# Graph attention with residual and layer norm on 8 cores: ScalarE makes nine of chunk 0's masks, h is made while x lands, more direct sums, an immediate threshold and a growing lead

## The chip, the cores and the metric

The kernel runs on the 8 cores of one Trainium2 chip. Every core has its own program and its own 1024 rows of the result; the cores exchange nothing. The metric is the device time of the slowest core in microseconds (us), the median of several executions. The engines of a core are TensorE (PE), VectorE (DVE), ScalarE (ACT), GpSimd (POOL) and SyncE (SP); each runs its own queue of instructions in order, and semaphores order the queues among each other.

## The reference

One graph-attention layer over 8192 nodes of 128 features, followed by a residual and a layer norm:

```python
h = x @ W                                            # 8192 x 128
e = leaky_relu((h @ a_src)[:, None] + (h @ a_dst)[None, :], 0.2)
valid = (adj > 0) & (h.sum(axis=1) != 0)[None, :]    # 8192 x 8192, int32 adj
att = where(valid, softmax(where(valid, e, -1e9), axis=1), 0)
L = valid.sum(axis=1)
attention = where(att >= 1e-4, att, 0) * L[:, None]  # 0 where the row's top is not above 1e-4
x = layernorm(x + elu(h + attention @ h))
```

## The kernel before, in words

A core holds the attention matrix turned: the 8192 neighbours lie on the partitions in 64 tiles of 128 (NT = 64), its own 1024 rows lie along the free axis, in three chunks c of 384, 384 and 256 rows (WIDTHS). For every chunk there are two passes over the 64 tiles.

**Pass one, the statistics.** For tile j the adjacency, cast to bf16 by its transfer, is made into a mask of 0 and 1 (`masks`, L700, in place, one instruction for a unit of 4 tiles in chunk 0 and of 8 tiles in chunks 1 and 2). Then `weights` (L800) forms the unnormalised weight `max(rho, b_j) * mask` of the tile, on DVE, or, for the tiles of POOLED, with two instructions on POOL (L523, L527). ACT turns each weight tile into a branch indicator (`branches`, L604, a Sigmoid with a steep scale), and PE sums mask and branch over the partitions (`row_stats`, L1184 and L1192). Tiles of DIRECT, in chunk 0 only, need no branch: PE multiplies the f32 weights by a column of D instead (L1199). Once all 64 tiles are summed, DVE reads the sums (`row_sums`, L818 to L823) and computes the threshold (`threshold`, L836 to L856), PE spreads it over the partitions (`tau_to_all`, L1225) and ACT copies it (`tau_copy`, L612).

**Pass two, the products.** The weights below the threshold are set to zero by DVE (`kept`, L811) or by ACT and POOL together (`over`, L643, then L514), as KEPT_TURNS says, and PE multiplies them with the scaled h (`products`, L1239).

The passes overlap. While the products of chunk c go on, the statistics of chunk c + 1 are made, and `weights_until(c, j)` says how far: LEAD = 8 tiles ahead of the product at hand, so that 8 tiles of chunk 1 come before the first product of chunk 0. In the kernel before, DVE makes three weight tiles of chunk 1 before it reads chunk 0's sums (SUMS_AFTER), and PE and ACT have the spread threshold behind tiles 67 and 69 (TAU_AFTER).

**Ahead of the passes**, x lands in 8 transfers of 512 KB (L431, SP's queue). PE computes the three columns that the logits need (L1145), in four groups of rows, ACT copies them (L564), PE turns them (L1133), DVE copies them into `cols` (L713) and a chain over DVE, PE and ACT leads to b, D, rho (L716 to L753). Adjacency transfers are issued by POOL (`load`, L467); 8 slots hold them, so unit n is issued once PE is through with unit n - 8. h itself is computed by `h_group` (L1118, four tiles of 128 columns, 16 groups), copied from PSUM by ACT (`h_copy`, L558) and scaled by POOL (L505). Before, the first three groups stand ahead of tile 0, the others behind every third tile of chunk 0; three PSUM banks (NHB) take them in turn.

The order on each engine is written out by its loops: every engine runs `for j in range(NT)` for chunk 0's statistics, and then the loops over (c, j) of the products, with `weights_until` as the common clock. Lines that the diff touches: `weights_until` L388, `masks_ahead` L774, DVE's loop L932 to L948, ACT's loop L647 to L664, PE's setup L1137 to L1150 and loop L1251 to L1270.

## Time and profile before

| | us |
|---|---|
| median of 3 runs | 235.04 (234.51 to 236.49) |
| profiled execution, own time | 235.68 |
| its slowest core (core 1), span from first to last instruction | 233.9 |
| spans of the 8 cores | 230.2 to 233.9 |
| granted TensorE clock, mean over a core's span | 0.915 to 0.934 of 2.4 GHz |
| busy on core 1: PE / DVE / ACT / POOL | 197.9 / 195.4 / 153.8 / 127.1 |

The stages of core 1, by the start of the instructions that open them: constants and x until about 25, statistics of chunk 0 until the sums are read at 74.4, threshold and a first lead of chunk 1 until the first product at 82.1, products of chunk 0 beside the statistics of chunk 1 until about 140, products of chunk 1 beside the statistics of chunk 2 until about 193, products of chunk 2 until 222, and the last chunk's output until 233.9. A busy share over the whole span mixes all of these; a stage is read from its own window.

### The profile page before, as it was taken

The numbers are of one execution on the slowest core, as the hardware profiler recorded it, in microseconds if no ns is written. First come the engines' busy times: TensorE is split into PE (matmuls) and PEld (weight loads), VectorE is DVE, ScalarE is ACT, GpSimd is POOL, SyncE is SP. The second block draws the span as 40 slices with busy tenths as digits, with TensorE's granted clock in tenths as the row PEclk, the third lists the DMA queues.
The fourth block names the chain that finished last, engine by engine and source line by source line (L and its number), as shares of the span: only waits on it lengthen the run. The fifth ranks groups of instructions, "written<-read, shape, count | busy, mean of one in ns | idle before, by whom it ended". The sixth has DMA issues, their size and how long they took to land.

```text
span 233.9 us, 4608 instructions; the slowest of 8 cores (230.2 to 233.9 us)
## 1 busy us (share of the span) xinstructions
PE 197.9 (85%) x1623; PEld 129.6 (55%) x1623; DVE 195.4 (84%) x463; ACT 153.8 (66%) x314; POOL 127.1 (54%) x166
## 2 busy tenths in 40 slices
PE   8698539899986299899999979999999699999900
PEld 7013439766435256566655646665656358888800
DVE  2003799999999999999999899999999776999560
ACT  2012889875777599799999689898999227800020
POOL 1015856997232089878778556676675636900000
PEclk9999967999996569999999999999999979999975
DMA  3998999999399927736754533843400002000100
GB/s 65 288 345 135 151 157 170 166 138 157 57 177 142 170 43 136 137 50 104 128 95 79 91 50 58 137 71 55 88 0 1 0 3 90 1 0 5 65 7 28
DMA packets 6798, 22.46 MB, mean 96 GB/s; under 512 B 1008, under 2 KB 1520, under 8 KB 6768
## 3 DMA queue, kind: packets, MB, share of 16 engines
q0 software_dynamic: 4608, 16.78, 44.4%
q1 hardware_dynamic: 2160, 5.31, 7.2%
q8 instruction: 15, 0.25, 0.4%
q14 instruction: 15, 0.12, 0.2%
HBM read 38.34 MB, written 0.52 MB: 166 GB/s over the span
## 4 chain that ended last, share of the span: by engine, by line
PE 38%; DVE 33%; DMA 9%; issue 7%; POOL 4%; ACT 3%; SPq 2%; DVEq 0%; ACTq 0%
PE acc_ps L1239 34%; DVE q_sb L800 18%; DVE mask L700 7%; DMA q_sb<-in_xT 5%; DMA mask<-in_adjT 5%; POOL q_sb L514 3%; DVE q_sb L811 2%; PE stat_ps L1192 2%; PE stat_ps L1184 2%; ACT branch L604 1%; POOL mask L467 1%; SPq L431 1%; ACT above L643 1%; DVE tau_sb L836 1%; DVE tau_sb L839 1%
## 5 line engine op out<-in xcount | busy, mean ns | idle before, releaser
L1239 PE MATMUL acc_ps<-q_sb,hD 128*128 128x384 f32 (+1 forms) x384 | 123.6, 469 | 3.5 <-DVE q_sb L811 2.0
L604 ACT ACTIVATE branch<-q_sb,b_steep 128x384 bf16<-128x384 f32 (+1 forms) x178 | 95.3, 568 | 22.5 <-DVE q_sb L800 22.1
L514 POOL TENSOR_TENSOR q_sb<-q_sb,above 128x384 f32<-128x384 f32 (+1 forms) x86 | 77.0, 909 | 39.2 <-ACT above L643 38.1
L800 DVE SCALAR_TENSOR_TENSOR q_sb<-rho_ps,b_col,mask 128x384 f32<-128x384 f32 (+1 forms) x188 | 97.0, 558 | 0.2
L1239 PEld LDWEIGHTS acc_ps<-q_sb,hD 128*128 128x128 f32 x384 | 70.3, 193 | 37.8 <-POOL q_sb L514 10.2
L643 ACT ACTIVATE above<-tau_row,E_steep 128x384 bf16<-128x384 f32 (+1 forms) x86 | 49.0, 582 | 1.0 <-POOL q_sb L514 0.2
L1184 PEld LDWEIGHTS stat_ps<-mask_parts,mask 128*128 128x128 bf16 x512 | 29.0, 98 | 35.8 <-ACT branch L604 21.9
L1184 PE MATMUL stat_ps<-mask_parts,mask 128*128 128x7 bf16 (+1 forms) x512 | 31.9, 168 | 16.2 <-ACT branch L604 15.8
L467 POOL DMA_DIRECT2D mask<-in_adjT x32 | 21.2, 672 | 31.0 <-DMA q_sb<-in_xT 15.1
L811 DVE SCALAR_TENSOR_TENSOR q_sb<-tau_ps,E_even,q_sb 128x256 f32<-128x256 f32 (+1 forms) x74 | 35.3, 517 | 1.3 <-ACT tau_row L612 1.3
L700 DVE TENSOR_SCALAR mask<-mask 128x1536 bf16<-128x1536 bf16 (+2 forms) x32 | 29.1, 908 | 1.5 <-DMA mask<-in_adjT 1.5
L1192 PE MATMUL stat_ps<-branch_parts,branch 128*128 128x6 bf16 x470 | 28.9, 166 | 0.0
L1192 PEld LDWEIGHTS stat_ps<-branch_parts,branch 128*128 128x128 bf16 x470 | 23.6, 96 | 0.0
L811 DVE SCALAR_TENSOR_TENSOR q_sb<-rho_ps,E_even,q_sb 128x384 f32<-128x384 f32 x32 | 19.0, 604 | 0.0
L505 POOL TENSOR_TENSOR hD<-hD,D_sb 128x512 f32<-128x512 f32 x14 | 14.9, 1068 | 0.2
L1118 PE MATMUL acc_ps<-W_sb,q_sb 128*128 128x128 f32 x88 | 13.9, 310 | 0.0
L713 DVE COPY cols<-stat_ps 128x12 f32<-128x12 f32 x8 | 0.8, 162 | 15.4 <-PE stat_ps L1133 15.4
L1118 PEld LDWEIGHTS acc_ps<-W_sb,q_sb 128*128 128x128 f32 x88 | 12.2, 216 | 1.3 <-ACT hD L558 0.7
L1199 PE MATMUL tau_ps<-q_sb,D_sb 128*1 128x384 f32 x28 | 11.3, 484 | 0.0
L1145 PE MATMUL acc_ps<-q_sb,Wa 128*3 128x512 f32 x24 | 8.3, 888 | 2.7 <-DMA q_sb<-in_xT 2.6
L619 ACT COPY oT<-acc_ps 128x384 f32<-128x384 f32 (+1 forms) x3 | 1.3, 437 | 13.2 <-PE acc_ps L1239 13.2
L564 ACT COPY q_sb<-acc_ps 99x512 f32<-99x512 f32 x3 | 1.8, 586 | 10.8 <-PE acc_ps L1145 10.8
(125 smaller groups left out, 111.2 us busy)
## 6 DMA issues: line engine op xcount, KB each, us to landing
mask<-in_adjT POOLq DMA_DIRECT2D x16, 384.0 KB, 8.5
mask<-in_adjT POOLq DMA_DIRECT2D x8, 768.0 KB, 8.1
q_sb<-in_xT SPq DMA_DIRECT2D x8, 512.0 KB, 10.4
mask<-in_adjT POOLq DMA_DIRECT2D x8, 512.0 KB, 5.3
q_sb<-in_x_own SPq DMA_DIRECT2D x1, 512.0 KB, 3.2
out_dram<-q_sb SPq DMA_DIRECT2D x2, 192.0 KB, 2.4
out_dram<-q_sb SPq DMA_DIRECT2D x1, 128.0 KB, 2.5
W_sb<-in_W SPq DMA_DIRECT2D x1, 64.0 KB, 1.9
```

What stands on the lines that cost most here:

```text
L467: pool.dma_start(mask_unit(n), adjT[c][n - UNIT0[c]]).then_inc(adj_loaded[slot(n)], 16)
L505: nc.gpsimd.tensor_tensor(hD[:, tiles, :], source[:, tiles, :], D_sb[:, tiles, :].broadcast_to([P, HB, F]), ALU.mult)\
L514: nc.gpsimd.tensor_tensor(place, place, above[:, m % NB, 0:WIDTHS[c]], ALU.mult)\
L604: nc.scalar.activation(branch[:, n % NV, 0:WIDTHS[c]], weights_of(c, j)[0], ACT.Sigmoid, bias=b_steep[:, j:j + 1], scale=STEEP).then_inc(b ...
L643: nc.scalar.activation(above[:, m % NB, 0:WIDTHS[c]], tau_row[:, c % 2, 0:WIDTHS[c]], ACT.Sigmoid, bias=E_steep[:, j:j + 1], scale=-STEEPER)\
L700: nc.vector.tensor_scalar(mask_unit(n), mask_unit(n), 0.0, None, ALU.is_gt)\
L800: nc.vector.scalar_tensor_tensor(out=place, in0=rho_ps[c % 2][:, 0:WIDTHS[c]], scalar=b_col[:, j:j + 1], in1=mask_of(c, j), op0=ALU.max, o ...
L811: nc.vector.scalar_tensor_tensor(out=place, in0=tau_ps[c % 2][:, 0:WIDTHS[c]], scalar=E_even[:, j:j + 1], in1=place, op0=ALU.is_le, op1=AL ...
L1118: last = nc.tensor.matmul(h_ps[g % NHB][:, t * F:(t + 1) * F], xT_sb[:, j * P:(j + 1) * P], W_sb[:, :], start=True, stop=True)
L1184: last = nc.tensor.matmul(stat[:, SK * i:SK * i + (1 if direct else 7)], m[:, i * P:(i + 1) * P], mask_parts[:, j, 0:1 if direct else 7], ...
L1192: last = nc.tensor.matmul(stat[:, SK * i + 1:SK * i + 7], branch[:, at, i * P:(i + 1) * P], branch_parts[:, j, :], start=False, stop=(j == ...
L1239: nc.tensor.matmul(acc_ps[c % 2][:, 0:WIDTHS[c]], hD[:, j, :], weights_of(c, j)[0], start=(j == 0), stop=(j == NT - 1)).then_inc(mm_done, 1)
```

## The change

Chunk 0's statistics are ordered anew on all engines.

- **Masks.** Nine of chunk 0's sixteen mask instructions (ACT_MASKED: units 4, 5, 6, 8, 9, 10, 12, 13, 14) move from DVE to ACT, as a Sigmoid with scale 2^40 and bias -2^39, in place and over the same 128x1536 bf16. ACT makes unit n + 1's mask at the second tile of unit n. DVE makes the masks of units 0 and 1 ahead of its first weights, and the other ones one tile before the unit instead of two. The first mask of chunk 1 follows the threshold. `wait_mask` picks the semaphore by the engine that made the mask.
- **Direct sums.** DIRECT grows from 14 tiles (26 to 52, even) to 23 (12 to 56, even), so 41 tiles of chunk 0 have a branch on ACT, where 50 had one.
- **POOLED** grows from 4 to 6 weight tiles of chunk 0.
- **h.** h_group 0, 1 and 2 stand between the row groups of PE's setup, h_group 3 behind the last turn, 4 to 8 ahead of tile 0, and 9 to 15 behind the odd tiles 1 to 13. ACT copies in the same order: groups 0 to 3 among the row copies, 4 and 5 among the exponentials of rho, 6 to 15 at tiles 0, 1, 2, 4, 6, ... 16. Two PSUM banks take the groups in turn, and two others the rows.
- **Threshold.** `row_sums(0)`, `threshold(0)`, `tau_to_all(0)` and `tau_copy(0)` directly follow tile 63 on their engines.
- **Lead.** In chunk 0's products the lead is min(8, 3 + (j + 1) // 2): 3 tiles of chunk 1 come before the first product, 8 are reached from product 9 on.

Computed and stored is the same. The diff, without the allocation of the new constant and semaphores:

```diff
--- before.py
+++ after.py
@@ -54,9 +54,9 @@
 
     KEPT_TURNS = ("DPPDP", "DP", 8 * "DPDPD" + 24 * "D")
     LEAD = 8
+    FIRST_LEAD = 3
     LEAD_GAIN = (64, 12)
     SUMS_AFTER = 3
-    TAU_AFTER = 4
     TAU_AT = (60, 58)
     LOAD_AFTER = 7
     OVER_LEAD = 2
@@ -64,9 +64,9 @@
     WARM = (7, 1, 1)
 
 
-    DIRECT = tuple(range(26, 54, 2))
-    DIRECT_COPY_AT, DIRECT_TURN_AT = 59, 62
-    POOLED = (20, 31, 42, 52)
+    DIRECT = tuple(range(12, 58, 2))
+    DIRECT_COPY_AT, DIRECT_TURN_AT = 60, 62
+    POOLED = (15, 23, 31, 39, 47, 55)
     POOL_LEAD = 5
     SCALED_FIRST = 12
     RHO_AT = 10
@@ -74,7 +74,10 @@
 
     REST_AT = {"negatives": (16, 18), "elu": (44, 48), "moments": (46, 50), "normalised": (56, 60)}
     GATED_AT = ((1, 24), (2, 18))
-    MASK_LEAD = 2
+    MASK_LEAD = (1, 2, 2)
+    ACT_MASKED = (4, 5, 6, 8, 9, 10, 12, 13, 14)
+    H_ROWS = (1, 1, 1, 0)
+    H_TURN, H_SPREAD = 1, 5
     PARTS_AT = 6
     GROUP = 4
     HB = 4
@@ -82,9 +85,12 @@
     QUADS = 4
     NQ = NH // QUADS
     ROWS = 32 * (QUADS - 1) + 3
-    NHB = 3
+    NHB = 2
+    H_FIRST = sum(H_ROWS) + H_TURN
+    H_HEAD = H_FIRST + H_SPREAD
     ALPHA, THR, EPS = 0.2, 1e-4, 1e-5
     STEEP = float(2 ** 115)
+    EDGE = float(2 ** 40)
     STEEPER = float(2 ** 126)
     TINY = 1e-30
 
...
@@ -164,7 +171,8 @@
         rho_ps = [bank(f"rho_ps{i}") for i in range(2)]
         tau_ps = [bank("tau_ps"), rho_ps[1]]
         o_ps = bank("o_ps")
-        h_ps = [acc_ps[0], acc_ps[1], o_ps]
+        h_ps = [acc_ps[0], acc_ps[1]]
+        rows_ps = [o_ps, rho_ps[1]]
         s_ps, k_ps = rho_ps, tau_ps[0]
         cols_ps = [stat_ps[1], stat_ps[0], rho_ps[0], rho_ps[1]]
         SK = 8
...
@@ -377,6 +387,14 @@
 
         BRANCHED = [g for g in range(NC * NT) if not is_direct(g // NT, g % NT)]
 
+        def wait_mask(eng, n):
+
+            acts = sum(k < n for k in ACT_MASKED)
+            if n in ACT_MASKED:
+                eng.wait_ge(mask_act, acts + 1)
+            else:
+                eng.wait_ge(mask_done, n + 1 - acts)
+
         def wait_weights(eng, c, j):
 
             before = sum(i < c * NT + j for i in POOLED)
@@ -388,7 +406,8 @@
         def weights_until(c, j):
 
             gain = max(j, 0) // LEAD_GAIN[c] if c + 1 < NC else 0
-            return min(NC * NT, (c + 1) * NT + j + 1 + LEAD + gain)
+            lead = LEAD if c else min(LEAD, FIRST_LEAD + (j + 1) // 2)
+            return min(NC * NT, (c + 1) * NT + j + 1 + lead + gain)
 
 
         sums_at = [min(j for j in range(NT) if weights_until(c, j) >= (c + 2) * NT) + SUMS_AFTER
@@ -470,6 +489,7 @@
             nc.gpsimd.memset(ident[:, :], 0.0).then_inc(consts_zeroed, 1)
             nc.gpsimd.memset(a3[:, 2:3], 1.0).then_inc(consts_ready, 1)
             nc.gpsimd.memset(eps_col[:, :], EPS).then_inc(consts_ready, 1)
+            nc.gpsimd.memset(edge_col[:, :], -EDGE / 2).then_inc(edge_ready, 1)
             pool.wait_ge(consts_zeroed, 1)
             nc.gpsimd.affine_select(out=ident[:, :], in_=ident[:, :], compare_op=ALU.not_equal,
                                     fill=1.0, base=0, pattern=[[-1, P]], channel_multiplier=1)\
@@ -523,7 +543,7 @@
                 nc.gpsimd.tensor_scalar(place, rho_row[:, 0:W0], 1.0, b_col[:, j:j + 1], ALU.min,
                                         ALU.max).then_inc(at_least_b, 1)
                 pool.wait_ge(at_least_b, m + 1)
-                pool.wait_ge(mask_done, unit_of(0, j) + 1)
+                wait_mask(pool, unit_of(0, j))
                 nc.gpsimd.tensor_tensor(place, place, mask_of(0, j), ALU.mult).then_inc(q_pool, 1)
 
             for j in range(NT):
@@ -559,10 +579,17 @@
                                h_ps[g % NHB][:, :]).then_inc(h_copied, 1)
 
 
+            copied = 0
             for g in range(NQ):
                 act.wait_ge(rows_done, g + 1)
-                nc.scalar.copy(sd_rows[:, g * 512:(g + 1) * 512], h_ps[g % NHB][0:ROWS, :])\
+                nc.scalar.copy(sd_rows[:, g * 512:(g + 1) * 512], rows_ps[g % 2][0:ROWS, :])\
                   .then_inc(rows_copied, 1)
+                for _ in range(H_ROWS[g]):
+                    h_copy(copied)
+                    copied += 1
+            for _ in range(H_TURN):
+                h_copy(copied)
+                copied += 1
             act.wait_ge(d_low_ready, 1)
             nc.scalar.activation(b_col[:, :], d_low[:, :], ACT.Exp, scale=1 - ALPHA).then_inc(b_ready, 1)
             nc.scalar.activation(D_raw[:, :], d_low[:, :], ACT.Exp, scale=ALPHA).then_inc(D_ready, 1)
@@ -571,10 +598,14 @@
             act.wait_ge(s_spread, 1)
             nc.scalar.activation(rho_row[:, 0:W0], rho_ps[0][:, 0:W0], ACT.Exp, bias=K_sb[:, 1:2],
                                  scale=ALPHA - 1).then_inc(rho_raw, 1)
+            h_copy(copied)
+            copied += 1
 
             act.wait_ge(s_spread, 3)
             nc.scalar.activation(rho_row[:, W0:W0 + 512], rho_ps[1][:, :], ACT.Relu, bias=K_sb[:, 0:1])\
               .then_inc(rho_link, 1)
+            h_copy(copied)
+            copied += 1
             act.wait_ge(rho_link, 2)
             nc.scalar.activation(rho_row[:, W0:R], rho_row[:, W0:R], ACT.Exp,
                                  scale=ALPHA - 1).then_inc(rho_rows_ready, 1)
@@ -644,9 +675,19 @@
                                      ACT.Sigmoid, bias=E_steep[:, j:j + 1], scale=-STEEPER)\
                   .then_inc(above_ready, 1)
 
+            def masks(n):
+
+                act.wait_ge(edge_ready, 1)
+                act.wait_ge(adj_loaded[slot(n)], lands(n))
+                nc.scalar.activation(mask_unit(n), mask_unit(n), ACT.Sigmoid, bias=edge_col[:, :],
+                                     scale=EDGE).then_inc(mask_act, 1)
+
             for j in range(NT):
-                if j % 3 == 1 and j // 3 < NH:
-                    h_copy(j // 3)
+                if j % UT[0] == 1 and unit_of(0, j) + 1 in ACT_MASKED:
+                    masks(unit_of(0, j) + 1)
+                if copied < H_HEAD or copied < NH and j >= 4 + 2 * (copied - H_HEAD):
+                    h_copy(copied)
+                    copied += 1
                 if not is_direct(0, j):
                     branches(0, j)
                 if j == DIRECT_COPY_AT:
@@ -654,13 +695,12 @@
                     nc.scalar.copy(direct_row[:, :], k_ps[0:1, 0:WIDTHS[0]]).then_inc(direct_copied, 1)
                 if j == RHO_AT:
                     rho_copy(1)
+            tau_copy(0)
             made, shown = NT, 0
             for c in range(NC):
                 for j in range(NT):
                     for g in range(made, weights_until(c, j - 1)):
                         branches(g // NT, g % NT)
-                        if g == NT + TAU_AFTER + 1:
-                            tau_copy(0)
                         if g == NT + RHO_AT:
                             rho_copy(2)
                     made = weights_until(c, j - 1)
@@ -701,7 +741,7 @@
                   .then_inc(mask_done, 1)
 
 
-            for bank in h_ps:
+            for bank in rows_ps:
                 nc.vector.memset(bank[:, :], 0.0).then_inc(banks_zeroed, 1)
 
 
@@ -744,6 +784,7 @@
             dve.wait_ge(b_ready, 1)
             nc.vector.tensor_tensor(E_col[:, :], D_col, b_col[:, :], ALU.mult).then_inc(E_ready, 1)
 
+            masks(0)
             dve.wait_ge(rho_raw, 1)
             nc.vector.tensor_scalar(rho_ps[0][:, 0:W0], rho_row[:, 0:W0], 1.0, None,
                                     ALU.min).then_inc(rho0_ready, 1)
@@ -774,14 +815,15 @@
             def masks_ahead(c, j):
 
                 n = unit_of(c, j)
-                if c == 0 and j == 0:
-                    masks(0)
-                if j % UT[c] == UT[c] - MASK_LEAD and n + 1 < NU:
-                    masks(n + 1)
+                if c == 1 and j == 0:
+                    masks(n)
+                if j % UT[c] == UT[c] - MASK_LEAD[c] and n + 1 < NU and n + 1 not in ACT_MASKED:
+                    if n + 1 != UNIT0[1] and n + 1 > 1:
+                        masks(n + 1)
 
             def weights(c, j):
 
-                dve.wait_ge(mask_done, unit_of(c, j) + 1)
+                wait_mask(dve, unit_of(c, j))
                 if j == 0:
                     if c == 0:
                         dve.wait_ge(rho0_ready, 1)
@@ -929,6 +971,7 @@
                                             root[:, 5, r:r + 1], ALU.subtract, ALU.mult)\
                       .then_inc(out_ready, 1)
 
+            masks(1)
             for j in range(NT):
                 masks_ahead(0, j)
                 if j not in POOLED:
@@ -937,15 +980,14 @@
                     twice_parts()
                 if j == SPREAD_AT:
                     too_spread()
+            row_sums(0)
+            threshold(0)
             ahead = NT
             for c in range(NC):
                 for j in range(NT):
                     for g in range(ahead, weights_until(c, j - 1)):
                         masks_ahead(g // NT, g % NT)
                         weights(g // NT, g % NT)
-                        if g == NT + SUMS_AFTER - 1:
-                            row_sums(0)
-                            threshold(0)
                     ahead = weights_until(c, j - 1)
                     if not is_pools(c, j):
                         kept(c, j)
@@ -1111,8 +1153,6 @@
             def h_group(g):
                 if g >= NHB:
                     pe.wait_ge(h_copied, g + 1 - NHB)
-                else:
-                    pe.wait_ge(rows_copied, NQ)
                 for t in range(HB):
                     j = g * HB + t
                     last = nc.tensor.matmul(h_ps[g % NHB][:, t * F:(t + 1) * F],
@@ -1134,20 +1174,27 @@
                                                ident[0:ROWS, 0:ROWS])
                 last.then_inc(cols_done, 1)
 
-            pe.wait_ge(banks_zeroed, NHB)
+            pe.wait_ge(banks_zeroed, 2)
+            made = 0
             for g in range(NQ):
-                if g >= NHB:
-                    pe.wait_ge(rows_copied, g + 1 - NHB)
+                if g >= 2:
+                    pe.wait_ge(rows_copied, g - 1)
                 for q in range(QUADS):
                     b = QUADS * g + q
                     if b * 512 % XC == 0:
                         pe.wait_ge(x_loaded[b * 512 // XC], 16)
-                    last = nc.tensor.matmul(h_ps[g % NHB][32 * q:32 * q + 3, :], Wa[:, :],
+                    last = nc.tensor.matmul(rows_ps[g % 2][32 * q:32 * q + 3, :], Wa[:, :],
                                             xT_sb[:, b * 512:(b + 1) * 512], start=True, stop=True)
                 last.then_inc(rows_done, 1)
                 if g:
                     turn_rows(g - 1)
+                for _ in range(H_ROWS[g]):
+                    h_group(made)
+                    made += 1
             turn_rows(NQ - 1)
+            for _ in range(H_TURN):
+                h_group(made)
+                made += 1
 
             pe.wait_ge(most_ready, 1)
             nc.tensor.transpose(k_ps[:, 2 * P:3 * P], d_most[:, :].broadcast_to([P, P]), ident[:, :])\
@@ -1232,9 +1279,7 @@
                 if c == 0 and j % HB == 0:
                     pe.wait_ge(h_scaled, j // HB + 1)
                 if j == 0:
-                    if c < 2:
-                        pe.wait_ge(h_copied, NH)
-                    else:
+                    if c == 2:
                         pe.wait_ge(oT_copied, c - 1)
                 nc.tensor.matmul(acc_ps[c % 2][:, 0:WIDTHS[c]], hD[:, j, :], weights_of(c, j)[0],
                                  start=(j == 0), stop=(j == NT - 1)).then_inc(mm_done, 1)
@@ -1248,15 +1293,16 @@
                                                ident[:, :])
                 last.then_inc(o_turned, 1)
 
-            for g in range(NHB):
+            for g in range(H_FIRST, H_HEAD):
                 h_group(g)
             for j in range(NT):
                 if j == DIRECT_TURN_AT:
                     direct_turned()
                 row_stats(0, j)
-                if j % 3 == 2 and NHB + j // 3 < NH:
-                    h_group(NHB + j // 3)
+                if j % 2 == 1 and H_HEAD + j // 2 < NH:
+                    h_group(H_HEAD + j // 2)
             pe.wait_ge(h_copied, NH)
+            tau_to_all(0)
             summed = NT
             for c in range(NC):
                 for j in range(NT):
@@ -1265,8 +1311,6 @@
                         due = weights_until(c, j - 1)
                         for g in range(summed, due):
                             row_stats(g // NT, g % NT)
-                            if g == NT + TAU_AFTER - 1:
-                                tau_to_all(0)
                         summed = due
                     if c + 1 < NC and j == TAU_AT[c]:
                         tau_to_all(c + 1)
```

## Rows read from the trace of the kernel before

**Rows 1.** Busy time by engine in stretches; columns: stretch, then busy (instructions), granted clock, DMA share, GB/s
```profile
35.00:64.00 29.00, 27.69 (x342) 20.41 (x341) 29.00 (x48) 21.99 (x43) 21.13 (x26) 0.95 0.86 137
82.10:123.00 40.90, 39.93 (x362) 24.07 (x358) 40.73 (x74) 38.82 (x77) 34.86 (x38) 0.96 0.57 98
```

**Rows 2.** Timeline of DVE, chunk 0's statistics; start us, us, engine, line, operation, count, idle before
```profile
28.26 0.56 DVE L700 TENSOR_SCALAR mask<-mask 128x1536 bf16<-128x1536 bf16 x1 [1.55 <-DMA mask<-in_adjT]
...
40.32 1.95 DVE L700 TENSOR_SCALAR mask<-mask 128x1536 bf16<-128x1536 bf16 x1
...
63.76 0.54 DVE L700 TENSOR_SCALAR mask<-mask 128x1536 bf16<-128x1536 bf16 x1
...
70.94 0.94 DVE L700 TENSOR_SCALAR mask<-mask 128x3072 bf16<-128x3072 bf16 x1
71.81 2.70 DVE L800 SCALAR_TENSOR_TENSOR q_sb<-rho_ps,b_col,mask 128x384 f32<-128x384 f32 x5
```

**Rows 3.** Timeline of DVE, the thresholds of chunks 0 and 1, and two kept tiles
```profile
74.44 0.15 DVE L818 TENSOR_REDUCE sums<-stat_ps 128x3 f32<-128x9 f32 x1
...
74.77 1.31 DVE L836 TENSOR_TENSOR tau_sb<-sums,rho_col 128x3 f32<-128x3 f32 x1
...
77.64 1.66 DVE L800 SCALAR_TENSOR_TENSOR q_sb<-rho_ps,b_col,mask 128x384 f32<-128x384 f32 x3
...
89.64 0.61 DVE L811 SCALAR_TENSOR_TENSOR q_sb<-tau_ps,E_even,q_sb 128x384 f32<-128x384 f32 x1
...
132.03 0.17 DVE L818 TENSOR_REDUCE sums<-stat_ps 128x3 f32<-128x9 f32 x1 [0.51 <-PE stat_ps L1192]
...
134.50 0.16 DVE L856 TENSOR_SCALAR tau_sb<-tau_sb 128x3 f32<-128x3 f32 x1
```

**Rows 4.** ACT by line and shape; busy us, mean ns, idle before
```profile
L604 ACT ACTIVATE branch<-q_sb,b_steep 128x384 bf16<-128x384 f32 x114 | 65.6, 608 | 15.6 <-DVE q_sb L800 15.2 <-PE stat_ps L1192 0.4
L604 ACT ACTIVATE branch<-q_sb,b_steep 128x256 bf16<-128x256 f32 x64 | 29.8, 497 | 6.9 <-DVE q_sb L800 6.9
```

**Rows 5.** Timeline of ACT: the table load, a copy of h, five branches in a row
```profile
25.74 1.28 ACT L604 ACT_TABLE_LOAD   x1
...
38.19 0.57 ACT L558 COPY hD<-acc_ps 128x512 f32<-128x512 f32 x1
38.66 1.63 ACT L604 ACTIVATE branch<-q_sb,b_steep 128x384 bf16<-128x384 f32 x3
...
72.45 2.72 ACT L604 ACTIVATE branch<-q_sb,b_steep 128x384 bf16<-128x384 f32 x5 [0.45 <-DVE q_sb L800]
```

**Rows 6.** Timeline of PE: setup, h groups at either clock, one pair of tiles, the first products
```profile
18.20 2.12 PE L1145 MATMUL acc_ps<-q_sb,Wa 128*3 128x512 f32 x8
...
33.67 2.05 PE L1118 MATMUL acc_ps<-W_sb,q_sb 128*128 128x128 f32 x8
...
41.14 1.14 PE L1118 MATMUL acc_ps<-W_sb,q_sb 128*128 128x128 f32 x8
42.11 0.22 PE L1184 MATMUL stat_ps<-mask_parts,mask 128*128 128x7 bf16 x3
...
63.11 0.23 PE L1184 MATMUL stat_ps<-mask_parts,mask 128*128 128x7 bf16 x3
...
63.41 0.81 PE L1199 MATMUL tau_ps<-q_sb,D_sb 128*1 128x384 f32 x2
64.15 0.23 PE L1184 MATMUL stat_ps<-mask_parts,mask 128*128 128x7 bf16 x3
...
82.10 4.54 PE L1239 MATMUL acc_ps<-q_sb,hD 128*128 128x384 f32 x8
```

**Rows 7.** Busy time in stretches at either clock, and one without adjacency in flight; columns as in Rows 1
```profile
26.60:30.90 4.30, 0.00 (x0) 0.00 (x0) 2.75 (x7) 3.54 (x8) 3.87 (x11) 1.00 1.04 160
30.90:37.60 6.70, 4.41 (x51) 4.38 (x52) 6.67 (x16) 5.79 (x12) 3.17 (x4) 0.50 1.07 161
60.00:62.50 2.50, 2.50 (x30) 1.73 (x30) 2.50 (x6) 1.96 (x4) 0.84 (x2) 1.00 0.02 4
```

3 lines of the change are left out of this document (added).

## The prediction

> **What bounds the kernel now.** I read the busy time by stretches first, then the timelines of DVE, ACT and PE in chunk 0's statistics. From 35 to 64 us DVE is busy all 29.00 us, PE 27.69, ACT 21.99, POOL 21.13 [rows 1]: DVE sets the pace of chunk 0. In its timeline the first mask that it waits for lands at 28.26, and a mask costs 0.54 us alone but up to 1.95 in the middle of the stage [rows 2]. Five weights fill the time from 71.81 to 74.44 [rows 2, 3], so one follows the other after 0.525 us. From 82.10 to 123 DVE is busy 40.73 of 40.90 us, PE 39.93, ACT 38.82 [rows 1]: three engines nearly full. DVE has no idle row until 132.03, where it waits 0.51 us for PE [rows 3]. So I count how much sooner DVE gets through the same tiles. An earlier first product alone is worth nothing while DVE is late for the following ones.
>
> **Masks and POOLED on DVE.** The nine masks take 0.54 to 1.95 us each, 9.1 us in all, some 8.5 in steps; two more POOLED tiles take 2 x 0.525 = 1.05 off. Against it, unit 1's mask now stands ahead of tile 0: tiles 0 and 1 were made before 28.26 and now follow it, +1.05. Left to itself DVE would start its weights at 28.26 + 0.56 = 28.82 and need 58 x 0.525 = 30.5, five masks for 3.3 and 1.1 for the small splits: tile 63 at 63.7, where it was done at about 72.9 (71.81 + 2 x 0.525). That is 9.2 us sooner, 8.5 of it saved and 0.87 only moved (chunk 1's first mask, at 70.94 [rows 2], now follows the threshold). It only holds if ACT and PE keep up.
>
> **ACT's new load.** The trace shows no mask on ACT. The branch is the same operation with a column bias: 608 ns at 384 columns, 497 at 256 [rows 4], so 0.87 ns a column. For 1536 columns that is 608 + 1152 x 0.87 = 1.61 us, or, as branches follow each other after (2.72 - 0.61)/4 = 0.525 us [rows 5] for their 0.608, 1.52 us in the queue. Bounds: DVE's 0.54 for the same tile [rows 2], and four branches, 2.1. I take 1.52, as the row with the same function and operands is the nearest.
> The Trainium skill has a rule against this move: "ScalarE: Activation LUTs", Rules for kernel authors, gives max and min to VectorE, being up to about three times faster in bf16. By the same page's cost (about 280 ns + 0.833 ns a column, an estimate from What ACT_TABLE_LOAD costs) the mask is 1.56 us, and nine of them would end the sum below 0.5 us sooner. No row here shows it.
>
> **When ACT can begin.** PE gets three h groups between the row groups. One takes 42.11 - 41.14 = 0.97 us at full clock [rows 6]. The first hides in the wait for x, the second pushes its row group by 0.7, the third lands ahead of the last row group, which began at 18.20 and had to wait for x anyway [rows 6]: together I estimate 1.3 us, and 0.3 for the fourth. The whole chain to b and rho is 1.6 later. On DVE this is hidden: before, the tiles began at 25.6 and the second mask came at 28.26 [rows 2]. Without that cover it would cost the full 1.6. On ACT it shows: the table load began at 25.74 and took 1.28 [rows 5]; 1.6 later, and behind three copies of h at 0.47 (38.66 - 38.19 [rows 5]) and a short wait, the first branch starts at about 30.7.
>
> **The three rails of chunk 0.** ACT from 30.7: 41 branches x 0.525 = 21.5, ten copies of h x 0.47 = 4.7, two small copies 0.8, nine masks x 1.52 = 13.7; sum 40.7, so 71.4. It also waits some 0.8 for PE, as the copy at tile 16 needs the h group behind tile 13: 72.2.
> PE starts tile 0 at about 33.5 (the splits of E and D are ready no sooner) and needs seven h groups 6.8, 41 branched tiles x 0.15 = 6.2, 23 direct ones x 0.89 = 20.5 (a pair takes 64.15 - 63.11 = 1.04 [rows 6]) and 1.3 for turning the direct sums: 34.8, so 68.3 at best; behind ACT's early tiles and copies about 70.5.
> DVE waits for ACT's masks from tile 16 on and ends with ACT. Adding 0.5 for the last branch and PE's sums, DVE reads the sums at 72.7, before at 74.44 [rows 3]. The adjacency does not limit this: from 60.0 to 62.5 the DMA share is 0.02 [rows 7], all 16 units have landed. POOL's two further tiles fit in its 8 us of idle time in 35 to 64 [rows 1]; they are branched tiles (15, 23, ...), so ACT would wait if POOL fell behind the transfer that it issues one step earlier.
>
> **Threshold and lead.** From the read of the sums to the end of the threshold chunk 1 takes 134.56 - 132.03 = 2.5 us, chunk 0 77.64 - 74.44 = 3.2, as one small operation lasts 1.31 beside POOL [rows 3]; I take 2.5, since POOL's h scaling runs earlier now. So DVE is free at 75.2. Up to the kept tile 10, where both kernels are 8 tiles ahead again, it makes 18 weights (9.45), three masks of chunk 1 (2.6, from 71.81 - 70.94 each [rows 2]), four kept tiles (2.1) and the gate (0.3): 14.5, so 89.7. Before it is at 89.64 [rows 3]. The three weights that stood ahead of the sums, and five more of the lead that stood ahead of the first kept tile, only move behind it. The first product comes near 78.3 instead of 82.10, but what follows it is paced by DVE, and at tile 10 nothing is left. No wait appears for tau: PE and ACT are through at about 76.6, DVE's first kept tile at 77.6.
>
> **Sum.** DVE -8.5 -1.05 +1.05, threshold -0.7; against it +8.8 of idle time behind ACT's masks, +0.5 for the last tile's sums; what is left at tile 10 is 0.0 to 0.1. The profiled execution has 235.68 (span 233.9 and 1.8 around it) and stays there; it lies 0.64 above the median 235.04, so the median stays at **235.0**.
>
> **Rivals.**
> *ACT is not the rail.* If its masks are cheaper or it begins sooner, PE ends the stage: 68.3 and 0.5 for the last sums, 68.8 instead of 72.7, so 3.9 less: 231.1. For it: my start of ACT at 30.7 is an addition of small delays. Against it: PE would need ACT's copies without any wait. Chance 0.17.
> *PE bounds the products, not DVE.* Then the first product's 3.8 counts, less five tiles' sums x 0.15 = 0.75: 232.0. For it: PE is idle only 1 us from 82.10 to 123 [rows 1]. Against it: DVE is idle even less, and PE's idle time is spent waiting. Chance 0.15.
> *Slower: PE's clock.* After 4.3 us without a matmul the granted clock went from 1.00 (2.4 GHz) to 0.50 (1.2 GHz), and stayed there to 37.6, 4.4 us into the new work [rows 7]. An h group then takes 2.05 against 1.14 [rows 6]. I expect only 3 us of idle time (30.5 to 33.5) as five h groups now fill the stretch before, and the full clock. If it is halved, three or four of the seven groups take 0.9 to 1 more each, and ACT's copies at tiles 4 to 16 wait for them: +2.9, 237.9. It decides if the clock is 0.50 when tile 0 starts. The same end comes from a mask of 1.85 us on ACT (9 x 0.33). Chance together 0.20.
> *The change does not do what it says:* DVE's masks were slow beside POOL, and if the five that stay are as slow as the 1.95 one, the removal saves less; but DVE has 8.8 us of idle time to take that from, so the time stays at 235.0; it is inside the forecast.
>
> **How the numbers follow.** Forecast (within 1%, 232.7 to 237.4) 0.48; the two faster rivals 0.32; the slower one 0.20. One per cent is about what a measurement of this kernel can tell from no change. The range goes from 231.0, PE's rail, to 238.0, the halved clock; four-branch masks (+5.2, 240.2) are left out. The likeliest case alone spans 233.0 to 237.0.
>
> **What would show it.** A mask on ACT of 1.5 to 1.6 us; DVE idle some 8 us in 40 to 73 behind ACT's masks; ACT without idle time from 45 on; sums read at 72.7; first product near 78; kept tile 10 within 1 us of 89.6; granted clock 1.00 at 34 to 38. The sum is wrong if ACT shows idle time between tiles 16 and 60, or if DVE does from 80 to 123.

## The result and the profile after

The kernel after takes **243.59 us** (median; 243.09 to 244.0) against 234.77 (234.05 to 236.49) of before on the same chip: ratio **1.0364**, interval 1.0302 to 1.0425. By the ratio it is 8.5 us slower, and outside the range of the forecast (231.0 to 238.0). Ratios leave out executions that fell in the chip's slower state. The profiled execution took 243.91, its slowest core 242.0, the others 237.1 to 240.4 (all of before: 230.2 to 233.9). All rows of after below are of core 4, the slowest, where no other is named.

The page, groups by line: out<-in, count | busy us, mean ns | idle before and what ended it:
```profile
L842 DVE SCALAR_TENSOR_TENSOR q_sb<-rho_ps,b_col,mask 128x384 f32<-128x384 f32 (+1 forms) x186 | 95.6, 558 | 12.4 <-ACT mask L682 12.3
L682 ACT ACTIVATE mask<-mask,edge_col 128x1536 bf16<-128x1536 bf16 x9 | 14.1, 1564 | 0.0
```
A mask costs ACT 1.56 us, and DVE stands idle for 12.3 us behind these nine.

Timeline of DVE from chunk 0's fourth unit to the kept tile 10 (start us, us, engine, line, operation, count, idle before):
```profile
36.18 2.17 DVE L842 SCALAR_TENSOR_TENSOR q_sb<-rho_ps,b_col,mask 128x384 f32<-128x384 f32 x4
44.77 2.19 DVE L842 SCALAR_TENSOR_TENSOR q_sb<-rho_ps,b_col,mask 128x384 f32<-128x384 f32 x4 [6.41 <-ACT mask L682]
48.72 1.67 DVE L842 SCALAR_TENSOR_TENSOR q_sb<-rho_ps,b_col,mask 128x384 f32<-128x384 f32 x3 [1.76 <-ACT mask L682]
51.20 1.67 DVE L842 SCALAR_TENSOR_TENSOR q_sb<-rho_ps,b_col,mask 128x384 f32<-128x384 f32 x3 [0.81 <-ACT mask L682]
52.78 0.55 DVE L740 TENSOR_SCALAR mask<-mask 128x1536 bf16<-128x1536 bf16 x1
53.24 2.19 DVE L842 SCALAR_TENSOR_TENSOR q_sb<-rho_ps,b_col,mask 128x384 f32<-128x384 f32 x4
56.00 2.19 DVE L842 SCALAR_TENSOR_TENSOR q_sb<-rho_ps,b_col,mask 128x384 f32<-128x384 f32 x4 [0.57 <-ACT mask L682]
...
77.63 0.17 DVE L860 TENSOR_REDUCE sums<-stat_ps 128x3 f32<-128x9 f32 x1 [2.15 <-PE stat_ps L1239]
...
79.70 0.95 DVE L740 TENSOR_SCALAR mask<-mask 128x3072 bf16<-128x3072 bf16 x1
...
84.67 4.00 DVE L740 TENSOR_SCALAR mask<-mask 128x3072 bf16<-128x3072 bf16 x1
...
93.84 2.37 DVE L740 TENSOR_SCALAR mask<-mask 128x3072 bf16<-128x3072 bf16 x1
...
98.76 0.60 DVE L853 SCALAR_TENSOR_TENSOR q_sb<-tau_ps,E_even,q_sb 128x384 f32<-128x384 f32 x1
```
The sums are read at 77.63 (before 74.44 [rows 3]): 3.2 us later. Tile 10 is kept at 98.76 (before 89.64 [rows 3]): another 5.9 us. The two marks share the loss unevenly: before, a mask and three weights of chunk 1 (0.87 and 1.58 us) stand ahead of the read of the sums, now they stand behind it. Counted alike, chunk 0 loses 5.6 us and the stretch up to tile 10 loses 3.5: 4.5 in two masks that take 4.00 and 2.37 us where the first takes 0.95, less 1.1 that the threshold is shorter. From there to the end it is 143.2 us, before 144.3.

Timeline of ACT: its longest wait for PE, its first mask, and one period of its masks:
```profile
35.56 0.59 ACT L578 COPY hD<-acc_ps 128x512 f32<-128x512 f32 x1 [3.02 <-PE acc_ps L1158]
...
43.15 1.58 ACT L682 ACTIVATE mask<-mask,edge_col 128x1536 bf16<-128x1536 bf16 x1
...
52.37 0.61 ACT L635 ACTIVATE branch<-q_sb,b_steep 128x384 bf16<-128x384 f32 x1 [0.20 <-DVE q_sb L842]
53.89 0.61 ACT L635 ACTIVATE branch<-q_sb,b_steep 128x384 bf16<-128x384 f32 x1 [0.90 <-DVE q_sb L842]
54.41 1.56 ACT L682 ACTIVATE mask<-mask,edge_col 128x1536 bf16<-128x1536 bf16 x1
55.88 1.11 ACT L635 ACTIVATE branch<-q_sb,b_steep 128x384 bf16<-128x384 f32 x2
56.89 1.56 ACT L682 ACTIVATE mask<-mask,edge_col 128x1536 bf16<-128x1536 bf16 x1
58.36 1.11 ACT L635 ACTIVATE branch<-q_sb,b_steep 128x384 bf16<-128x384 f32 x2
59.37 1.56 ACT L682 ACTIVATE mask<-mask,edge_col 128x1536 bf16<-128x1536 bf16 x1
60.84 1.92 ACT L635 ACTIVATE branch<-q_sb,b_steep 128x384 bf16<-128x384 f32 x3
63.66 0.61 ACT L635 ACTIVATE branch<-q_sb,b_steep 128x384 bf16<-128x384 f32 x1 [0.90 <-DVE q_sb L842]
64.18 1.56 ACT L682 ACTIVATE mask<-mask,edge_col 128x1536 bf16<-128x1536 bf16 x1
```
Masks 8 and 12 begin at 54.41 and 64.18: sixteen tiles take 9.77 us. In a period ACT waits 0.20 and 0.90 us for DVE's weights, while DVE waits for ACT's masks. From its first branch (29.45) to its last of chunk 0, ACT is idle 2.58 us for DVE's weights, the same on all eight cores within 0.03, and 4.03 us for PE's h groups, which is 0.40 to 4.58 on the eight. Core 1 has 0.40. Three rows of it, of PE, ACT and DVE:
```profile
31.82 1.14 PE L1158 MATMUL acc_ps<-W_sb,q_sb 128*128 128x128 f32 x8
...
39.87 1.58 ACT L682 ACTIVATE mask<-mask,edge_col 128x1536 bf16<-128x1536 bf16 x1
...
74.35 0.17 DVE L860 TENSOR_REDUCE sums<-stat_ps 128x3 f32<-128x9 f32 x1 [2.15 <-PE stat_ps L1239]
```
Its first ACT mask and its sums both come 3.28 us before those of core 4. So the wait for PE at the start of the stage is what parts these two cores.

Timeline of POOL beside the masks of 4.00 and 2.37 us:
```profile
83.59 0.91 POOL L534 TENSOR_TENSOR q_sb<-q_sb,above 128x384 f32<-128x384 f32 x1 [9.00 <-ACT above L674]
84.45 0.59 POOL L486 DMA_DIRECT2D mask<-in_adjT  x1
85.06 0.92 POOL L534 TENSOR_TENSOR q_sb<-q_sb,above 128x384 f32<-128x384 f32 x1
85.93 1.04 POOL L525 TENSOR_TENSOR hD<-hD,D_sb 128x512 f32<-128x512 f32 x1
86.93 0.91 POOL L534 TENSOR_TENSOR q_sb<-q_sb,above 128x384 f32<-128x384 f32 x1
...
94.35 1.03 POOL L525 TENSOR_TENSOR hD<-hD,D_sb 128x512 f32<-128x512 f32 x1
95.34 1.64 POOL L534 TENSOR_TENSOR q_sb<-q_sb,above 128x384 f32<-128x384 f32 x1
```
From the transfer's issue at 84.45 four operations follow without a gap up to 87.84, and the mask ends at 88.67, 0.83 behind them: it did its own work behind all four, not behind one. The mask of 2.37 ends at 96.21, again 0.83 behind a POOL operation (94.35 to 95.38), and here it is POOL's next one that is long, 1.64 us for 0.91. The Trainium skill ("SBUF — State Buffer", Who interferes with whom) says that DVE in its two-port modes contends with GpSimd for a shared pair of ports, and that whoever issues first holds the pair for its whole instruction while the other is blocked. The trace agrees that either blocks the other, but one instruction here lasts at most 1.04 us, and the mask of 4.00 lost 3.05. Why it lost to four in a row is open.

Timeline of PE around its idle time, and busy time in stretches (PE, PEld, DVE, ACT, POOL with instructions, granted clock, DMA share, GB/s):
```profile
33.15 0.22 PE L1231 MATMUL stat_ps<-mask_parts,mask 128*128 128x7 bf16 x3 [3.91 <-DVE branch_parts L803]
...
33.47 2.05 PE L1158 MATMUL acc_ps<-W_sb,q_sb 128*128 128x128 f32 x8
...
35.68 2.06 PE L1158 MATMUL acc_ps<-W_sb,q_sb 128*128 128x128 f32 x8
...
37.88 1.14 PE L1158 MATMUL acc_ps<-W_sb,q_sb 128*128 128x128 f32 x8
```
```profile
34.00:38.00 4.00, 4.00 (x41) 3.88 (x40) 3.97 (x10) 1.83 (x4) 1.68 (x2) 0.54 1.03 156
38.00:42.00 4.00, 3.74 (x49) 3.46 (x49) 0.35 (x1) 4.00 (x9) 1.83 (x3) 1.00 1.06 164
82.10:123.00 40.90, 37.55 (x338) 22.32 (x339) 40.87 (x68) 35.46 (x70) 29.23 (x32) 0.83 0.55 98
```
After 3.91 us without a matmul two h groups take 2.05 us, the third 1.14; from 33.20 to 37.60 the granted clock is 0.50 (1.2 GHz). From 82.10 to 123 DVE is still busy throughout, with fewer instructions (68 for 74 [rows 1]), and PE has idle time.

### The profile page after: what moved, and what is told of

Read it like the earlier page. It is cut to its first block, busy times and chain, and to the rows that moved or that the text cites. A ratio compares the mean times of both kernels' runs of the same rounds, so it can differ in the third digit from the quotient of the medians.

```text
span 242.0 us, 4584 instructions; the slowest of 8 cores (237.1 to 242.0 us)
## 1 busy us (share of the span) xinstructions
PE 206.1 (85%) x1614; PEld 131.2 (54%) x1614; DVE 187.8 (78%) x451; ACT 162.0 (67%) x314; POOL 129.2 (53%) x171
## 4 chain that ended last, share of the span: by engine, by line
PE 39%; DVE 22%; issue 12%; ACT 10%; DMA 9%; POOL 4%; SPq 2%; DVEq 0%; ACTq 0%
PE acc_ps L1284 31%; DVE q_sb L842 11%; DMA q_sb<-in_xT 5%; ACT branch L635 5%; DMA mask<-in_adjT 4%; DVE mask L740 4%; ACT mask L682 3%; PE acc_ps L1158 3%; POOL q_sb L534 3%; DVE q_sb L853 2%; PE stat_ps L1231 2%; PE stat_ps L1239 2%; ACT above L674 1%; SPq L450 1%; POOL mask L486 1%
## 5 line engine op out<-in xcount | busy, mean ns | idle before, releaser
L1284 PE MATMUL acc_ps<-q_sb,hD 128*128 128x384 f32 (+1 forms) x384 | 126.9, 478 | 5.6 <-DVE q_sb L853 4.3
L842 DVE SCALAR_TENSOR_TENSOR q_sb<-rho_ps,b_col,mask 128x384 f32<-128x384 f32 (+1 forms) x186 | 95.6, 558 | 12.4 <-ACT mask L682 12.3
L635 ACT ACTIVATE branch<-q_sb,b_steep 128x384 bf16<-128x384 f32 (+1 forms) x169 | 89.8, 565 | 15.7 <-DVE q_sb L842 15.3
L1231 PEld LDWEIGHTS stat_ps<-mask_parts,mask 128*128 128x128 bf16 x512 | 28.4, 98 | 40.9 <-ACT branch L635 27.6
L1239 PE MATMUL stat_ps<-branch_parts,branch 128*128 128x6 bf16 x443 | 27.6, 166 | 0.0
L740 DVE TENSOR_SCALAR mask<-mask 128x3072 bf16<-128x3072 bf16 (+2 forms) x23 | 22.2, 965 | 2.5 <-DMA mask<-in_adjT 2.5
L1239 PEld LDWEIGHTS stat_ps<-branch_parts,branch 128*128 128x128 bf16 x443 | 22.3, 97 | 0.0
L1158 PE MATMUL acc_ps<-W_sb,q_sb 128*128 128x128 f32 x128 | 20.1, 311 | 0.1
L1158 PEld LDWEIGHTS acc_ps<-W_sb,q_sb 128*128 128x128 f32 x128 | 17.9, 217 | 2.1 <-issue 1.7
L1246 PE MATMUL tau_ps<-q_sb,D_sb 128*1 128x384 f32 x46 | 18.5, 484 | 0.0
L525 POOL TENSOR_TENSOR hD<-hD,D_sb 128x512 f32<-128x512 f32 x14 | 14.5, 1042 | 0.1
L682 ACT ACTIVATE mask<-mask,edge_col 128x1536 bf16<-128x1536 bf16 x9 | 14.1, 1564 | 0.0
L578 ACT COPY hD<-acc_ps 128x512 f32<-128x512 f32 x14 | 8.1, 581 | 7.1 <-PE acc_ps L1158 7.1
```

The costliest lines, as they stand in the source:

```text
L635: nc.scalar.activation(branch[:, n % NV, 0:WIDTHS[c]], weights_of(c, j)[0], ACT.Sigmoid, bias=b_steep[:, j:j + 1], scale=STEEP).then_inc(b ...
L682: nc.scalar.activation(mask_unit(n), mask_unit(n), ACT.Sigmoid, bias=edge_col[:, :], scale=EDGE).then_inc(mask_act, 1)
L740: nc.vector.tensor_scalar(mask_unit(n), mask_unit(n), 0.0, None, ALU.is_gt)\
L842: nc.vector.scalar_tensor_tensor(out=place, in0=rho_ps[c % 2][:, 0:WIDTHS[c]], scalar=b_col[:, j:j + 1], in1=mask_of(c, j), op0=ALU.max, o ...
L1158: last = nc.tensor.matmul(h_ps[g % NHB][:, t * F:(t + 1) * F], xT_sb[:, j * P:(j + 1) * P], W_sb[:, :], start=True, stop=True)
L1231: last = nc.tensor.matmul(stat[:, SK * i:SK * i + (1 if direct else 7)], m[:, i * P:(i + 1) * P], mask_parts[:, j, 0:1 if direct else 7], ...
```

## The experiments

One core's timeline can mislead: in one execution the cores' spans lie 4 to 8 us apart. So I read the same marks on all eight cores of each profiled execution: when DVE reads chunk 0's sums, when it keeps tile 10, and the span. Means over the eight, with the ratio of the timed runs:

| kernel | ratio (interval) | sums | tile 10 | span |
|---|---|---|---|---|
| before | 1 | 72.07 | 87.49 | 231.55 |
| e14: order of masks alone | 1.0021 (0.9986 to 1.0055) | 73.10 | 87.96 | 232.43 |
| e13: early h alone | 1.0076 (1.0033 to 1.012) | 73.53 | 89.37 | 232.97 |
| e12: both | 1.0112 (1.0074 to 1.0151) | 74.44 | 89.84 | 234.24 |
| e6: + threshold at once | 1.0181 (1.0125 to 1.0237) | 73.39 | 91.83 | 234.97 |
| e5: + lead from 3 | 1.0265 (1.0228 to 1.0302) | 73.73 | 94.87 | 237.10 |
| e1: + 23 direct sums, six POOLED | 1.028 (1.0123 to 1.0437) | 73.97 | 95.10 | 237.10 |
| after: + nine masks on ACT | 1.0364 (1.0302 to 1.0425) | 76.06 | 97.19 | 239.16 |
| e9: after without the direct sums | 1.0532 (1.0451 to 1.0612) | 78.84 | 99.97 | 242.80 |
| e7: before + nine masks on ACT | 1.0173 (1.014 to 1.0206) | 76.55 | 92.01 | 235.95 |

Going down from before to after, no ratio is below the one above it, though neighbours' intervals overlap. From e6 down to e9 the sums are read ahead of chunk 1's first mask and three weights (2.5 us), in the other rows behind them, so between the two groups only tile 10 compares. The marks are of one execution each; that of e12 took 240.34 us, for a median of 238.12. I began with the largest suspect, ACT's masks.

**e1_dve_masks: after, all masks on DVE.**
```diff
-    ACT_MASKED = (4, 5, 6, 8, 9, 10, 12, 13, 14)
+    ACT_MASKED = ()
```


> The changed kernel with all masks back on DVE; all other parts of the change stay. Theory A (two losses: ACT's masks and DVE's weights wait for each other in turn through chunk 0, and POOL holds up chunk 1's second mask): without ACT's masks DVE needs 28.8 + 58 x 0.525 + 12.3 for the masks + 1.1 = 72.7 for chunk 0, the sums are read at about 74 instead of 77.6, the collision at tile 70 stays; 243.6 - 3.6 = 240.0. Theory B (the lead and the collision alone, ACT's masks cost nothing): within 1 us of the changed kernel.


Measured 241.68 us. DVE waits for no ACT mask, and yet its slowest core reads the sums at 75.46, not near 72:
```profile
75.46 0.17 DVE L860 TENSOR_REDUCE sums<-stat_ps 128x3 f32<-128x9 f32 x1 [6.33 <-PE stat_ps L1239]
```
It is 6.33 us idle behind PE (1.72 to 6.34 on the eight cores). With 23 direct sums, at 1.05 us a pair, PE is a second rail right behind ACT's: from 33.0 to 75.4 it is idle 3.4 us in all, for ACT's branches. ACT in turn waits 13.4 us for the weights that POOL makes, and POOL starts these behind its issues of transfers, which wait for PE:
```profile
61.38 2.13 ACT L635 ACTIVATE branch<-q_sb,b_steep 128x384 bf16<-128x384 f32 x4 [4.08 <-POOL q_sb L547]
```
The direct sums and the two further POOLED tiles were never changed apart, so how they share this is open. The mask of 4.00 us is there too, on all eight cores. Taking ACT's masks away gains 1.9 us (2.1 in the mean sums and span; the ratio's interval is wide), where theory A had 3.6.

**e2_lead8 and e3_mask17_early: after, without the meeting at tile 70.** e2 gives the lead of before; e3 keeps the lead of 3 and makes the second unit's mask right behind the first.
```diff
-    FIRST_LEAD = 3
+    FIRST_LEAD = 8
```


> The changed kernel with the lead of 8 tiles from the first product on. Theory A: chunk 1's second mask is then made ahead of the first kept tile, while POOL is idle, and takes 0.9 instead of 4.0 us; 3.1 less, 240.5. Theory C (DVE's work up to tile 10 is what counts, wherever it stands, and POOL would delay another instruction as much): no change, 243.6. Theory D (the short lead starts the products sooner, which is a gain): slower than the changed kernel by up to 2.6, 246.


```diff
                 if c == 1 and j == 0:
                     masks(n)
+                    masks(n + 1)
...
```


> The changed kernel with chunk 1's second mask right behind its first one, so ahead of the kept tiles; the lead stays at 3. Theory A: the mask takes 0.9 instead of 4.0 us, 3.1 less in all, 240.5. Theory C (the delay by POOL falls on another instruction): 243.6. If only one of this and the lead of 8 gains, the lead itself has a price.


Measured 242.85 (1.0328, 1.0222 to 1.0433) and 242.39 (1.0336, 1.019 to 1.0482). DVE of e2's slowest core:
```profile
78.11 0.17 DVE L860 TENSOR_REDUCE sums<-stat_ps 128x3 f32<-128x9 f32 x1 [1.50 <-PE stat_ps L1239]
...
78.66 1.34 DVE L881 TENSOR_TENSOR tau_sb<-tau_sb,sums 128x3 f32<-128x3 f32 x1
...
85.51 0.95 DVE L740 TENSOR_SCALAR mask<-mask 128x3072 bf16<-128x3072 bf16 x1
...
95.94 0.61 DVE L853 SCALAR_TENSOR_TENSOR q_sb<-tau_ps,E_even,q_sb 128x384 f32<-128x384 f32 x1
```
The same mask takes 0.95 us, and tile 10 comes 17.8 us behind the sums instead of 21.1 (e3: 18.0). The meeting is the cause of 3 us at tile 10, as theory A had it. At the end only 1 to 3 of them are left: 0.7 to 0.8 us by the timed runs, with wide intervals, 1.2 (e2) and 2.9 (e3) by the mean span. In e2 part returns, because e2, like before, has a mask of 2.1 us or more just behind tile 10, where after and e3 have 0.94.

**e4_pe_busy: after, with 15 idle matmuls into a free bank ahead of tile 0.**
```diff
             for g in range(H_FIRST, H_HEAD):
                 h_group(g)
+            ones = ones_col[:, :].broadcast_to([P, P])
+            for _ in range(15):
+                nc.tensor.matmul(o_ps[:, 0:P], ones, ones, start=True, stop=True)
```


> The changed kernel with 15 idle matmuls on PE between its h groups and tile 0, which fill the 3.9 us in which the granted clock fell to 0.50. Theory A: the clock is 1.00 when tile 0 starts, the two h groups at 33.5 and 35.7 take 1.1 instead of 2.05, ACT's copies come 1.8 us sooner, and with them its first mask and all that follows: 241.8. Rival (the wait of ACT and DVE on each other absorbs it): 243.6.


Measured 242.18, 1.0285 (1.0184 to 1.0386). Busy time of its slowest core in the stretches where PE was idle, and behind them:
```profile
30.00:34.00 4.00, 3.50 (x41) 3.34 (x41) 4.00 (x9) 3.07 (x6) 3.09 (x6) 1.00 1.05 161
34.00:38.00 4.00, 3.80 (x56) 3.59 (x53) 3.96 (x8) 2.81 (x6) 1.68 (x2) 1.00 1.06 161
```
The granted clock stays at 1.00 (2.4 GHz) where after has 0.54. The sums come 1.1 us sooner on the mean (74.93), so the halved clock is real and worth about 1 us: the slower rival's mechanism, at a third of its price. ACT's wait for the h groups falls only from 3.03 to 2.24 us on the mean of the cores: its tenth copy of h, ahead of tile 4, still stands behind PE's tiles 0 and 1, and PE starts these when DVE's splits are ready (33.72 here, 33.15 in after).

**e5_old_masks_sums and e6_old_masks_sums_lead8.** e5 is e1 with the direct sums and POOLED of before, e6 is e5 with the lead of 8.
```diff
-    DIRECT = tuple(range(12, 58, 2))
-    DIRECT_COPY_AT, DIRECT_TURN_AT = 60, 62
-    POOLED = (15, 23, 31, 39, 47, 55)
+    DIRECT = tuple(range(26, 54, 2))
+    DIRECT_COPY_AT, DIRECT_TURN_AT = 59, 62
+    POOLED = (20, 31, 42, 52)
```


> The changed kernel with all masks on DVE, and the 14 direct sums and 4 POOLED tiles of the kernel before; h made early, threshold at once and growing lead stay. Theory A, extended by the first call (the 23 direct sums with the h groups make PE a second rail that ends at 75.5 even with the masks on DVE): PE's rail is 8 us shorter, DVE's sets the end as before, sums read at 73.5 to 74.5; then 2.0 later to tile 10 (short lead) and 4.5 of collisions with POOL: 235 + 5 = 240. Rival E (h made early delays the start and is the real price): sums read after 75.5.

> The one before with the lead of 8 from the start, so what is left of the change is h made early and the threshold at once. Theory A: no collision at tile 70; tile 10 some 3 us sooner than with the short lead, at about 91.5; 236.5. Rival E: 238 or more.


Measured 241.61 and 239.22. e5's sums are back at 74.38 on its slowest core, as theory A had it and not behind 75.5, but its tile 10 is at 95.51, behind the same 4.00 and 2.37. So 6 us of the loss are there without any of ACT's masks or the new direct sums. e6 takes 2 us of that out, and lies above 238: there rival E was right that more stays.

**e7_before_nine_masks and e8_before_three_masks.** The kernel before, with ACT making the nine masks, or three (units 5, 7, 9), between its branches.
```diff
+            for j in range(NT):
+                if j % UT[0] == 1 and unit_of(0, j) + 1 in ACT_MASKED:
+                    masks(unit_of(0, j) + 1)
...
```


> The kernel before with the nine masks on ACT and nothing else. ACT then has 50 branches x 0.525 = 26.3, 16 copies of h x 0.47 = 7.5, 0.8 and nine masks x 1.47 = 13.2: 47.8 from 27.0, so 74.8 without any wait, and the waits of ACT and DVE on each other (9.8 us for 16 tiles in the changed kernel) on top. Theory A: sums read at 77 to 79, 238 to 240. Rival B (ACT's masks are free): 8.5 us off DVE, 228.

> The kernel before with three masks on ACT, those of units 5, 7 and 9, which cost DVE 1.95, 1.20 and 1.47 us, and never two in a row. ACT has 4.4 us more, of 7 us idle in 35 to 64. Theory A: DVE's rail gets 4.2 us shorter, ACT and PE keep up, sums read at 70.5, 231 to 232. If PE or the transfers take over: 233 to 235.


Measured 239.96, and 237.28: 1.0096 (1.0054 to 1.0138). Nine masks cost 4.5 us at the sums (78.81 on the slowest core, in theory A's range). The waits that theory A put on top are not the reason: ACT waits 0.5 us for DVE on the mean, so its own work fills the stage. Three masks, fewer than would fill ACT, still cost 1 to 3 us, and both theories missed this. On the mean of the cores DVE's masks fall by 3.5 us, but it waits 3.65 for ACT's and 1.0 more for the adjacency; on the slowest core it waits for ACT's three 1.66, 1.56 and 0.33 us, and then:
```profile
72.17 0.96 DVE L723 TENSOR_SCALAR mask<-mask 128x3072 bf16<-128x3072 bf16 x1 [1.43 <-DMA mask<-in_adjT]
```

**e9_after_old_sums: after, with the direct sums and POOLED of before** (the diff of e5, with ACT's masks left on).


> The kernel after, with the 14 direct sums and the 4 POOL-made weights of before; the nine ACT masks and the lead from 3 stay. Theory A (ACT and DVE wait for each other in chunk 0, so work taken off ACT is what the 23 direct sums buy): nine more branches on ACT, 9 x 0.525 = 4.7 us, and two weights back on DVE; in part hidden while ACT waits for DVE's weights. Sums read at 80 to 82 instead of 77.63, time 246 to 248. Rival B (ACT's masks alone set the pace, the direct sums give nothing, as with all masks on DVE, where the old sums ended 1.1 us sooner): sums read within 0.5 us of 77.6, time 243 to 244.


Measured 247.38; the slowest core reads the sums at 80.61. Theory A. With the two POOLED tiles the direct sums are worth 3.9 us (1.0532 to 1.0364) while ACT makes masks, and nothing while DVE makes them (e5 to e1).

**e10_before_spread_scaling and e11_before_scaling_behind_masks.** Could before gain from fewer meetings of masks and POOL?
```diff
-                if j % 3 == 2 and j // 3 < SCALED_FIRST:
-                    scale_h(j // 3)
+                if j % 5 == 4 and j // 5 < SCALED_FIRST:
+                    scale_h(j // 5)
```
```diff
                 if j % 3 == 2 and j // 3 < SCALED_FIRST:
+                    if j // 3 >= 2:
+                        pool.wait_ge(mask_done, 5 + (j // 3 - 2) // 2)
                     scale_h(j // 3)
```


> The kernel before, with POOL's scaling of the h groups at every fifth tile of chunk 0 instead of every third. Theory (DVE's masks in chunk 0 are slow because they meet POOL's work: 5.9 to 9.1 us for masks that would take 0.54 each alone): fewer meetings between the 12th and the 40th tile, more behind it; sums read 0 to 2 us sooner, time 233 to 235. Rival (the number of meetings is the same and only moves): the sums are read within 0.5 us of 74.44, time within 0.5 of before. Slower rival: the late scalings meet the masks of the second half and chunk 1's first, or h is late for the first products: 236 to 238.

> The kernel before, with each of POOL's h scalings from the third on held until a DVE mask of chunk 0 is done, so that it starts behind the mask and not beside it. Theory (a mask costs 0.54 us where POOL is idle and up to 1.95 beside it): masks of chunk 0 at 0.54 to 1.0, sums read 1 to 4 us sooner than 74.44, time 231 to 234. Rival (POOL is needed in time for its own weights, ACT waits for them, and the gain turns into idle time of DVE or ACT): sums within 1 us of 74.44, time 234 to 237.


Measured 1.0001 (0.9954 to 1.0049) and 1.0031 (0.9996 to 1.0066). Chunk 0's masks sum to 12.46 and 13.25 us on the mean of the cores, before 13.04. The sums are read at 72.10 and 71.95, before at 72.07: both rivals. POOL's own weights and transfers meet the masks as well; one core of e10 has masks of 3.07 and 3.06 us. No version beat before.

**e12_old_threshold_too: e6, with the threshold back in its old place.**
```diff
-            row_sums(0)
-            threshold(0)
             ahead = NT
...
                         weights(g // NT, g % NT)
+                        if g == NT + SUMS_AFTER - 1:
+                            row_sums(0)
+                            threshold(0)
...
```


> The kernel after with all masks on DVE, the direct sums and POOL's weights of before, the lead of 8, and now also the threshold where before has it (behind three weights of the lead; ACT's and PE's part behind four and six tiles of chunk 1). What is left of the change is h made while x lands, the third h bank given up, and chunk 1's first mask at chunk 1's first weight. Theory A (DVE's 2.1 us idle for PE's last sums and the 3 us of work that now stands behind it are the rest of the loss): sums read at 74.4 to 75.2, kept tile 10 at 89.7 to 90.5, time 235 to 236.3 against 239.2 with the threshold at once. Rival B (the h groups in the wait for x, and the slow PE clock behind them, cost by themselves): kept tile 10 at 91.5 or later, time 237.5 to 239. Rival C (h is cheaper where PE waits for x): tile 10 before 89, time 233 to 234.5.


Measured 238.12. The old place gives 1.6 us back by the timed runs, 2.0 at tile 10, 0.7 in the mean span. In e6, as in after, DVE idles 2.1 us for PE's last sums; with three weights and a mask ahead of them it does not. But 2.6 us are left: the time lies in rival B's range, as does tile 10 on the slowest core (92.79).

**e13_early_h_alone and e14_before_mask_order** divide these. e13 is before with h made while x lands; e14 is before with the new order of DVE's masks:
```diff
-    MASK_LEAD = 2
+    MASK_LEAD = (1, 2, 2)
...
+            masks(0)
             dve.wait_ge(rho_raw, 1)
...
+            masks(1)
             for j in range(NT):
                 masks_ahead(0, j)
...
```


> The kernel before with one part of the change alone: h made while x lands (two banks for the rows, two for h), all else as before: masks, their order, direct sums, POOL's weights, the lead of 8 and the threshold. Theory A (the early h groups cost DVE next to nothing in the setup chain, but POOL's scalings then meet more of DVE's masks): masks of chunk 0 some 0.5 to 1 us longer in all on the mean of the cores, time 235.5 to 236.7. Theory B (they are free, and what the kernel with the old threshold lost is the order of the first masks): time within 0.8 of before. Theory C (they cost all of it): 237 to 238.5.

> The kernel before with another part of the change alone: the order of DVE's masks (unit 0's ahead of rho, unit 1's ahead of tile 0, the next ones one tile before their unit instead of two, chunk 1's first at chunk 1's first weight); h, sums, lead and threshold as before. Theory A (tiles 0 and 1 no longer fill the wait for unit 1's adjacency): 0.5 to 1.1 us later on DVE from there on, time 235.3 to 236.5. Theory B (the order is all that the kernel with the old threshold lost): 237 to 238. Rival (the masks meet POOL less often in the new order and win it back): within 0.5 of before or faster.


Measured 237.25 and 236.47 (before on that chip: 235.74). Early h alone costs 1.8 us, the order 0.5, which cannot be told from nothing; together 2.3 of the 2.6 of e12. So e13's time is that of theory C, though its masks grew as in theory A, and e14 is theory A, although chunk 0's masks fall to 12.08 us there. In e13 DVE's setup is hardly later (its first step behind the turned rows at 22.16, before at 21.94, means), but chunk 0's masks take 13.85 us for 13.04, and the sums come 1.5 later. ACT's first branch comes at 29.2 for 26.9 (means), with seven copies of h ahead of it. That POOL's scalings now meet more masks fits with this and was not tested by itself.

## Why the prediction was wrong

Against the forecast tile 10 comes 9.06 us late (98.76 for 89.7): the sums +4.93, the threshold -0.43, the eight-ahead stretch +4.56. Its steps in order:

*Masks on DVE.* Right: chunk 0's masks on DVE fall from 13.04 to 4.18 us on the mean, 8.9 saved for 8.5. The kernel could not use them.

*ACT's new load.* The price was right: 1.564 us for 1.61, and 1.47 to 1.48 in the queue for 1.52 (54.41 to 55.88). The Trainium skill's rule ("ScalarE: Activation LUTs", Rules for kernel authors), which gives max and min to VectorE, spoke against the move, if the mask's comparison is put beside them. The trace agrees: 1.56 us on ACT for 0.55 on DVE, and the move alone made before 4.1 us slower (e7).

*When ACT can begin.* Too late by 1.25: the first branch came at 29.45, not 30.7. The h groups pushed the setup chain by 0.2, not 1.6. The cover on DVE was read from one core: before's slowest waited for its second mask until 28.26 [rows 2], the other seven had it at 26.1 to 27.6. With the masks on DVE, e13 shows that early h costs 1.8 us, which I counted as hidden on DVE.

*The three rails of chunk 0* is **the step that failed first**. I added ACT's work (72.2), PE's (70.5) and let DVE follow the later one, with 0.8 us of waiting on ACT and 0.5 behind it. The work was no more than that: the sum even has one copy of h twice (the third ahead of the first branch is also the first of the ten). But ACT's last branch ends at 76.44, 4.2 late, for two waits that the sum lacks.
First, ACT waits 4.03 us for PE's h groups, 3.02 of it at one place: the copy ahead of tile 4 needs the group behind PE's tile 1. I had both numbers, ACT at 30.7 and PE at 33.5, and looked only at the copy ahead of tile 16. About 1 us of this is the halved clock (e4). Core 1, which waits 0.40, reads the sums 3.28 sooner.
Second, ACT and DVE wait for each other once in four units, 2.58 us on ACT in all. ACT's mask 8 stands behind branch 27 on ACT's queue, this waits for DVE's weight 27, and DVE makes that only behind its own mask 7 (52.78), so ACT idles 1.1 us in a period. Then DVE idles for mask 8. Two units at 2.48 us and one pair of 4.81 make 9.77 for 16 tiles, where ACT's work alone is 8.6 (three masks at 1.47, eight branches at 0.52). No run takes this wait out by itself.
The tail is 1.19 us for 0.5. Together: start -1.25, work -0.3, waits +5.8, tail +0.7: the 4.93. PE's rail was short too: with ACT's masks gone it still ended at 75.46 (e1).

*Threshold.* 2.07 us for 2.5: no small operation met POOL.

*Threshold and lead, the 14.5 us to tile 10.* **The second failed term.** It was 19.06, as three masks took 7.32 us (0.95, 4.00, 2.37) where I counted 2.6 from one row [rows 2]. Rows 2 already showed a mask at 3.6 times its price beside POOL; I used the range for chunk 0 and a single value for chunk 1. A lead of 3 puts the first kept tiles, and with them POOL's run of work, in front of the second unit's mask. I wrote that weights only move behind tile 10's mark; what they move into had another price. And threshold at once leaves DVE idle for 2.15 us ahead of the sums, while three weights of chunk 1 could be made; the old place gave 1.6 back (e6 to e12).

*PE's clock.* I expected 3 us of idle time and the full clock; it was 3.91 and 0.50, for about 1 us (e4) where the rival had 2.9. *What follows tile 10 is the same*: 143.2 for 144.3 on the slowest cores, 142.0 for 144.1 on the mean. 1 to 2 us come back there, 1.2 of it the mask that in before takes 2.1 us just behind the mark.

The prediction's own sign of a wrong sum came: ACT idle between tiles 16 and 60. What happened, ACT behind PE's h groups, ACT and DVE in lockstep and chunk 1's masks beside POOL, was not among the rivals, except for the halved clock; both faster ones needed the rails to be independent, as the forecast did. What stays open: why early h makes chunk 0's masks dearer, and how the parts share the loss when they are taken in another order.

## What to carry to other kernels

Adding up each engine's work gives a lower bound, not a time: where two engines feed each other, write out one period of the pattern with each queue in order and find who stands behind whom. Do the same for the start of a stage, where one engine begins later than another. Take the price of an operation that another engine can block from its worst neighbour where it will stand, and read marks and covers on all cores before calling a wait hidden. In this stage three engines were nearly full, and even three masks at the right price had no place on another engine (e8).

## What the runs showed of the hardware

A DVE mask of 128x3072 in bf16 took 0.95 us beside an idle POOL and 4.00 us beside four POOL operations without a gap, on all eight cores of five kernels (after, e1, e4, e5, e9) within 0.01 us. Even a 128x3 operation took 1.34 us for 0.16 in e2. The mask of 2.37 us shows the other side: POOL's next operation took 1.64 us for 0.91. In after's core 4, PE's granted clock was 0.50 behind 3.91 us without a matmul; on its core 1 it was 1.00 behind 1.85 us without one; and it stayed at 1.00 when matmuls on constants filled the gap (e4).
